# K's second and third bf16 parts formed from a rest that VectorE takes from PSUM, in a gated cross-attention block

**Trace summary.** One profiled execution on the slowest core, in us unless ns is written; L12 is line 12 of the kernel. 1 busy time (PEld: TensorE's weight loads), 2 busy tenths in 40 slices (PEclk: granted clock), 3 DMA queues, 4 the chain that ended last, 5 costly groups with the idle time before them and its releaser, 6 DMA issues.

```text
span 815.9 us, 24662 instructions
## 1 busy us (share of the span) xinstructions
PE 737.6 (90%) x8306; PEld 636.4 (78%) x8306; DVE 549.9 (67%) x1351; ACT 511.6 (63%) x1185; POOL 399.5 (49%) x451
## 2 busy tenths in 40 slices
PE   3589699999999999999999999897799999999997
PEld 2467587877888788788788787665798898989996
DVE  2267376677677677677767767665776958677675
ACT  2337376677676677667767666565565666665663
POOL 4535255455555546545555554302544555464543
PEclk9879899999999999999999999898999999999999
DMA  4798988788798888889868888700010100101000
GB/s 111 160 179 225 217 164 194 171 185 181 162 189 174 182 181 182 187 169 184 185 162 186 184 170 174 163 25 27 7 39 2 46 27 27 52 0 51 0 27 26
DMA packets 93617, 101.48 MB, mean 124 GB/s; under 512 B 35384, under 2 KB 86912, under 8 KB 90496
## 3 DMA queue, kind: packets, MB, share of 16 engines
q1 hardware_dynamic: 93572, 100.89, 56.1%
HBM read 71.39 MB, written 29.21 MB: 123 GB/s over the span
## 4 chain that ended last, share of the span: by engine, by line
PE 62%; DVE 16%; issue 6%; DMA 6%; ACT 4%; SPq 3%; POOL 2%; ACTq 0%; DVEq 0%; POOLq 0%
PE psum L966 9%; PE psum L1080 7%; PE psum L907 7%; PE psum L890 7%; PE psum L953 7%; PE psum L1066 7%; PE psum L942 7%; DVE negmax L691 5%; PE psum L994 3%; DMA qs<-mrow 3%; PE psum L924 3%; ACT probs L540 3%; DVE probs L847 2%; PE psum L976 1%; PE psum L1053 1%
## 5 line engine op out<-in xcount | busy, mean ns | idle before, releaser
L691 DVE TENSOR_REDUCE negmax<-psum 100x1 f32<-100x361 f32 x512 | 257.5, 528 | 123.1 <-PE psum L890 120.8
L540 ACT ACTIVATE probs<-psum 128x400 f32<-128x400 f32 x384 | 181.1, 510 | 53.9 <-PE psum L953 50.9
L890 PE MATMUL psum<-ks,qs 96*100 96x361 bf16 x512 | 165.3, 334 | 23.2 <-DVE negmax L691 11.5
L496 POOL TENSOR_TENSOR sq_lo<-sq,sq_hi 128x512 fp32r<-128x512 f32 (+2 forms) x84 | 98.8, 1178 | 109.3 <-ACT sq_hi L640 109.3
L953 PE MATMUL psum<-qs,ks 98*128 98x100 bf16 x1536 | 134.8, 210 | 16.9 <-ACT probs L540 7.6
L953 PEld LDWEIGHTS psum<-qs,ks 98*128 98x128 bf16 x1536 | 100.5, 100 | 56.4 <-ACT probs L540 25.6
L847 DVE SCALAR_TENSOR_TENSOR probs<-psum,cw,probs 128x256 f32<-128x256 f32 x200 | 83.5, 477 | 54.4 <-PE psum L1080 53.7
L890 PEld LDWEIGHTS psum<-ks,qs 96*100 96x100 bf16 x512 | 64.2, 126 | 41.0 <-DVE negmax L691 29.3
L635 ACT ACTIVATE probs<-psum 128x512 f32<-128x512 f32 (+2 forms) x84 | 46.3, 551 | 71.8 <-PE psum L1066 71.8
L1080 PE MATMUL psum<-down_hi,sq_hi 128*128 128x256 f32 x300 | 85.5, 285 | 6.2 <-DVE probs L847 2.3
L446 POOL TENSOR_TENSOR ctx_lo<-ctx_raw,ctx_hi 128x722 fp32r<-128x722 f32 x31 | 49.4, 1594 | 76.9 <-ACT ctx_hi L523 76.9
(11 more groups left out here) (129 smaller groups left out, 1731.0 us busy)
## 6 DMA issues: line engine op xcount, KB each, us to landing
kscr<-kp SPq DMA_DIRECT2D x32, 541.5 KB, 6.4
ks<-kscr SPq DMA_DIRECT2D x32, 541.5 KB, 6.6
ctx_raw<-in_ctx_t SPq DMA_DIRECT2D x32, 361.0 KB, 3.3
ks<-kscr SPq DMA_DIRECT2D x32, 361.0 KB, 7.7
qs<-qscr SPq DMA_DIRECT2D x192, 50.0 KB, 7.0
ks<-kscr SPq DMA_DIRECT2D x32, 180.5 KB, 8.7
qscr<-qp SPq DMA_DIRECT2D x32, 150.0 KB, 5.7
xl<-in_x SPq DMA_DIRECT2D x32, 100.0 KB
```

What stands on the lines that cost most here:

```text
L496: nc.gpsimd.tensor_tensor(sq_lo[:, j % 3, 0:n], sq[:, j % 2, 0:n], sq_hi[:, j % 3, 0:n], ALU.subtract).then_inc(lo_ready, 1)
L540: nc.scalar.activation(probs[0:KT, i], psum[0:KT, SCORE_BANK[i % 2], 0:HPU * SQ], ACT.Exp, scale=SCALE).then_inc(exp_ready, 1)
L691: nc.vector.tensor_reduce(negmax[:, h:h + 1], psum[0:SQ, ROW_BANK[h % 2], 0:SK], axis=AX_X, op=ALU.max, negate=True).then_inc(max_ready, 1)
L890: mm(psum[0:SQ, ROW_BANK[h % 2], 0:SK], qs[0:ROWS, b.buf, h], ks[b.buf][0:ROWS, h * SK:(h + 1) * SK], start=True, stop=True).then_inc(row_ ...
```

**Timings so far.**

| what | before |
|---|---|
| median of three runs | 819.52 us |
| the profiled execution's own time | 818.42 us |
| its span in the profile | 815.9 us |
| PE (TensorE matmul) busy | 737.6 us, 90% |
| DVE (VectorE) busy | 549.9 us, 67% |
| ACT (ScalarE) busy | 511.6 us, 63% |
| POOL (GpSimd) busy | 399.5 us, 49% |
| chain that ended last | PE 62%, DVE 16%, issue 6%, DMA 6%, ACT 4% |
| K evictions by ScalarE to fp32 `kf` (line 545) | 64 of 562 ns |
| `kr` subtract on VectorE (line 715) | 32, median 956 ns |
| `kp` subtracts on GpSimd (lines 463, 466) | 32 each, median 1558 and 1463 ns |

**Reference program.**

```python
# x (32,100,256), ctx (32,361,256); 16 heads of 16
q = layernorm(x) @ Wq + bq;  k = ctx @ Wk + bk;  v = ctx @ Wv + bv
attn = softmax(q k^T / 4)                        # per head
x = x + tanh(g_xattn) * (attn v @ Wo + bo)
h = layernorm(x)
w = grouped_top2(sigmoid(h @ gate.T), gate_bias) # 8 experts, 2 groups
routed = sum_e w[e] * relu(h @ up[e].T)**2 @ down[e].T
shared = relu(h @ sup.T)**2 @ sdown.T
x = x + tanh(g_ffn) * (routed + shared)
```

**Change tried.** ScalarE no longer writes K in fp32 (`kf`); it evicts each half once, to bf16, as the first part. VectorE then forms the rest of each half in one fused operation, (PSUM + bias) - first part, into `kr`, in slots 1 and 5 instead of one subtract of both halves in slot 7. GpSimd makes the second part by multiplying `kr` by a broadcast one (rounding to bf16) instead of subtracting the first part from `kf`, and the third part as before. `k_ready`, which also frees the PSUM banks, is now counted by VectorE; ScalarE counts `k_first`, and its wait on `kp_ready` goes.

```diff
--- before.py
+++ after.py
@@ -60,7 +60,7 @@
 
 
 
-K_AT, X_AT, Q_AT, SUM_AT, DIV_AT, ATT_AT, OUT_AT, KR_AT = (0, 3), 5, 7, 2, 3, 6, 8, 7
+K_AT, X_AT, Q_AT, SUM_AT, DIV_AT, ATT_AT, OUT_AT, KR_AT = (0, 3), 5, 7, 2, 3, 6, 8, (1, 5)
 SPLIT_AT = 14
 TIMES_V_AT = {9: 0, 15: 1}
 PER_BURST = UNITS // len(TIMES_V_AT)
@@ -144,6 +144,7 @@
         g_raw, g_tanh = sb("g_raw", [128, 2]), sb("g_tanh", [128, 2])
         half_neg = sb("half_neg", [128, GT])
         eps_s = sb("eps_s", [128, GT])
+        one_s = sb("one_s", [128, 1])
 
 
         xl = sb("xl", [SQ, 3, E])
@@ -193,7 +194,7 @@
             kp = sb1("kp", [128, 3, 3, 2, SK], BF16)
             ctx_raw = sb1("ctx_raw", [128, CI, SK])
             ctx_hi, ctx_lo = (sb1(n, [128, 3, CI, SKP], F32R) for n in ("ctx_hi", "ctx_lo"))
-            kf, kr = sb1("kf", [128, 2, SK]), sb1("kr", [128, 2, SK])
+            kr = sb1("kr", [128, 2, SK])
             ks_buf = {i: sb1(f"ks{i}", [128, H * SK + KPAD], BF16) for i in (2, 0, 1)}
             ks = [ks_buf[i] for i in range(3)]
             vs = sb1("vs", [128, 3, NT, H, DV])
@@ -232,8 +233,8 @@
         m_in = [sem(f"m_in{i}") for i in range(3)]
         kscr_out = [sem(f"kscr_out{i}") for i in range(3)]
         x2_out = [sem(f"x2_out{i}") for i in range(3)]
-        k_mm, k_ready, kr_ready, k_chain, kp_ready = (
-            sem("k_mm"), sem("k_ready"), sem("kr_ready"), sem("k_chain"), sem("kp_ready"))
+        k_mm, k_first, k_ready, k_chain, kp_ready = (
+            sem("k_mm"), sem("k_first"), sem("k_ready"), sem("k_chain"), sem("kp_ready"))
         v_mm, v_ready = sem("v_mm"), sem("v_ready")
         row_mm, max_ready, mt_mm, mhi_ready, mrow_ready = (
             sem("row_mm"), sem("max_ready"), sem("mt_mm"), sem("mhi_ready"), sem("mrow_ready"))
@@ -460,8 +461,7 @@
                 if bl is not None:
 
                     gp.wait_ge(k_ready, 2 * bl.n + 2)
-                    nc.gpsimd.tensor_tensor(kp[:, b, 1], kf[:], kp[:, b, 0], ALU.subtract).then_inc(k_chain, 1)
-                    gp.wait_ge(kr_ready, bl.n + 1)
+                    nc.gpsimd.tensor_tensor(kp[:, b, 1], kr[:], one_s[:].unsqueeze(2).broadcast_to([128, 2, SK]), ALU.mult).then_inc(k_chain, 1)
                     gp.wait_ge(k_chain, bl.n + 1)
                     nc.gpsimd.tensor_tensor(kp[:, b, 2], kr[:], kp[:, b, 1], ALU.subtract).then_inc(kp_ready, 1)
 
@@ -556,10 +556,9 @@
                     if bl is not None and i in K_AT:
                         half = K_AT.index(i)
                         act.wait_ge(k_mm, 2 * bl.n + half + 1)
-                        wait(act, kp_ready, bl.n)
                         wait(act, kscr_out[bl.buf], bl.round * 16)
-                        split_first(kf[:, half], kp[:, bl.buf, 0, half], psum[:, (D0, D1)[half], 0:SK],
-                                    bk_s[:, half:half + 1], k_ready)
+                        nc.scalar.activation(kp[:, bl.buf, 0, half], psum[:, (D0, D1)[half], 0:SK], ACT.Identity,
+                                             bias=bk_s[:, half:half + 1]).then_inc(k_first, 1)
                     if bl is not None and i == X_AT:
                         act.wait_ge(xnt_mm, bl.n + 1)
                         wait(act, q_mm, bl.n)
@@ -661,6 +660,7 @@
         @block.vector
         def _(dve):
             nc.vector.memset(half_neg[:], -0.5)
+            nc.vector.memset(one_s[:], 1.0)
             for parts in (ctx_hi, ctx_lo):
                 nc.vector.memset(parts[:, :, :, SK:SKP].bitcast(F32), 0.0)
             for i in range(3):
@@ -709,10 +709,13 @@
                         wait(dve, att_ready, bf.n)
                         nc.vector.tensor_tensor(att0[:].rearrange("p (h d) -> p h d", h=H), pv[:, :, 0:D],
                                                 rden[:].unsqueeze(2).broadcast_to([SQ, H, D]), ALU.mult).then_inc(att0_ready, 1)
-                    if bl is not None and h == KR_AT:
-                        dve.wait_ge(k_ready, 2 * bl.n + 2)
-                        wait(dve, kp_ready, bl.n)
-                        nc.vector.tensor_tensor(kr[:], kf[:], kp[:, b, 0], ALU.subtract).then_inc(kr_ready, 1)
+                    if bl is not None and h in KR_AT:
+                        half = KR_AT.index(h)
+                        dve.wait_ge(k_first, 2 * bl.n + half + 1)
+                        if half == 0:
+                            wait(dve, kp_ready, bl.n)
+                        nc.vector.scalar_tensor_tensor(out=kr[:, half], in0=psum[:, (D0, D1)[half], 0:SK], scalar=bk_s[:, half:half + 1],
+                                                       in1=kp[:, b, 0, half], op0=ALU.add, op1=ALU.subtract).then_inc(k_ready, 1)
                     if bf is not None and h == OUT_AT + 1:
                         dve.wait_ge(o_mm, bf.n + 1)
                         dve.wait_ge(xb_ready, bf.n + 1)
```

**After the run.** New time over old: 1.013, so slower.

With the change the kernel took 830.04 us, the median of four runs (824.75 to 835.05), beside 819.37 us for the kernel before in four runs (818.65 to 821.73): a ratio of 1.013, 95% interval 1.0078 to 1.0182, so it is slower.

The account below looks back on a forecast made before the run. The prediction took VectorE's order ahead of TensorE's row scores to bound each step: 1.04 us before reduce seven against 0.49 us of room, 0.3 to 0.55 us lost in some 30 steps, 9 to 16 us, so 830 us, range 820 to 839.

Parts of the forecast that it names:

- What the change takes from ScalarE: Mid-step on ScalarE: two full-precision evictions of K, 0.55 us each, go; the exp behind the second pair could start 0.4 us earlier.
- How late reduce seven is: VectorE mid-step: two fused operations, 0.52 us each, 1.04 us ahead of reduce seven, moving its end from 416.22 to near 417.3.
- What TensorE loses: At head nine's row score: room of 0.49 us used up, TensorE waits some 0.55 us; 0.3 to 0.55 us lost per step.
- The total: Over some 30 attention steps: 9 to 16 us lost, nothing later in the step giving it back; 830 us.
- The strongest way to the other side: VectorE's operations overlap better and the exp's 0.4 us comes through in most steps: about 811 us; faster by over 0.5%, chance 0.09.
- The rivals: Follow-up rivals, second operation two reduces later: handoff of K's parts behind VectorE, 830 us or more; operation itself, 829 to 831.

**Why the prediction was right.**

**The main cause.** The changed kernel is slower because VectorE's second fused operation (0.58 us, on K's second half) stands ahead of reduce seven, for which TensorE's row score of head nine waits (a row score overwrites the one of two heads before, so that one's reduce must have ended), while the first one has already made the reduces late. Put behind reduce seven instead, with nothing else changed, the attention step went from 16.00 back to 15.65 us (15.60 us before the change) and the kernel to 817.9 us, 1.0024 of before (0.9993 to 1.0054). And the kernel before, with only one repeated reduce put ahead of reduce three and one ahead of reduce seven, went from a step of 15.60 to 15.98 us and took 1.0105 times as long.

**What the change takes from ScalarE.** The prediction said that without the fp32 evictions an exp would start 0.4 us earlier. It does: the third exp of the step began 4.27 us after the step's first reduce (415.45 less 411.18) and now 3.82 us after it. The kernel before with those evictions alone left out ran steps of mostly 15.21 to 15.34 us and took 0.9923 of the time. So the gain is there to be had by ScalarE's part, but the change eats it: head seven's row score stands ahead of the score unit that needed the earlier exp, and waits for reduce five, 0.49 us. The unit starts 4.86 us into the step, where it was 4.83 us. This was forecast, and holds.

**How late reduce seven is.** The prediction put two operations of 0.52 us, 1.04 us together, ahead of it. Each does hold up the next operation by 0.50 to 0.51 us (424.23 to 424.74, 427.44 to 427.94). But reduce seven ends 0.79 us later, counted from the step's first reduce, not 1.04 us. Before the change reduces five to seven began 0.50 us apart (three took 1.52 us), and the seventh began just as its own row score (issued at 415.29 us, 0.36 us long) had ended. Now the row scores are ready, and reduces five and six begin 0.44 us apart (two take 0.96 us). VectorE so catches up some 0.25 us, part of it ahead of reduce five. This term was mis-sized.

**What TensorE loses.** Between the end of reduce seven and the issue of head nine's row score there was 0.49 us of room before. The prediction took that off the 1.04 us, named 0.55 us as TensorE's wait, and took 0.3 to 0.55 us as the loss per step. Of the 0.79 us that it really is, the room leaves 0.30 us; the row score comes 0.35 us later in the step, and the step is 0.40 us longer. The range was right and 0.55 us too much, for the reason above.

**The total.** 28 steps of the profiled executions took 440.2 us before and 453.7 us after. One odd step of 19.08 us is 3.4 us of that difference; the other 27 lose 0.37 us each, 10 us. The medians differ by 10.7 us, where 9 to 16 us and 830 us were forecast. As forecast, nothing later in the step gives it back. That the median came within 0.1 us of 830 us is luck: the four runs lie 10.3 us apart, and the prediction's own wait of 0.55 us in each of 30 steps would have given some 836 us.

**The strongest way to the other side** was that VectorE's operations overlap better and the earlier exp comes through, for 811 us. The overlap was better by 0.25 us, but that isn't enough with both operations ahead: with the second one moved away the kernel was level with before, and of the kernels that hold both operations only the one with both cut to 8 columns had a shorter median step than before, 15.44 us.

**The rivals.** That GpSimd starts later behind VectorE (its first K operation waits 31.9 us in all) costs nothing that is seen: with the second operation moved two reduces later it waits 62.2 us, and the kernel took 0.9967 of before (0.9927 to 1.0007). That the fused operation is dear in itself is ruled out by the same run and by the repeated reduces.

**What stays open.** Every third step is 0.2 us longer than its neighbours with the change (16.2 us beside 16.0), with the second operation moved (15.85 beside 15.64), and by 0.13 us with the repeated reduces, where nothing of the change is present; it is rarely so before. The loop holds three steps, but no run isolates this. Nor is it shown what the single waits of 1.4 to 2.7 us early in some executions are. And the first fused operation was never moved: with only the second one put later, head seven's row score still waits 0.49 us for reduce five, so whether an order exists in which the earlier exp shortens the step, and the change wins, isn't known.

**What to carry to other kernels.**

An engine that is busy for 66% of the span can still set the time: what counts is what it has to do ahead of the one result that the next engine stands before. Count, for each operation that is put in its order, how much room the next consumer has, and try it one place later first; here one place was worth 0.35 us in a step of 16 us, and there are 32. Taking work off one engine gains nothing if it lands on another ahead of a result that a third one is about to need: here 23.5 us less of ScalarE's time went with 10.7 us more of the kernel's.

**What the runs showed of the hardware.**

A VectorE subtract of two SBUF tiles, 0.53 us alone, took 1.91 us when a GpSimd operation on SBUF (1.55 us) had begun 0.03 us before it. A fused operation with one input in PSUM and the other in SBUF kept within 581 to 595 ns in all steps, once wholly beside a GpSimd operation of 1.59 us on SBUF and mostly beside small ones or none. With the subtract of two SBUF tiles cut in halves and put behind reduces three and six, beside GpSimd's, a kernel of 820 us became one of 864 to 911 us; part of that is the lower clock told of next.

A wait in the middle of each step can cost more than itself. With the subtract moved, TensorE waited 1.49 us at one row score in a step of 17.2 us and kept its full clock (1.00, 2.4 GHz); in another it waited 1.57 us and came out of the wait at the lower clock, row scores going from 0.32 to 0.51 us, and with a granted clock of 0.83 that step took 20.7 us; with waits of 0.49 and 0.15 us (the change) it stayed at 1.00 between 383 and 431 us. Why one of the two long waits cost the clock and the other didn't isn't shown.
